# A four-pass graph kernel: a wait between two comparisons, halved sort exchanges, and another schedule for GpSimd's gathered rows

### What does this kernel compute?

```python
x = _layernorm(x + _L0_gnn_ref(x, edge_index, ...))            # attention: exp(leaky(a_src[src] + a_dst[dst])), segment sums
x = _layernorm(x + _L1_gnn_ref(x, ...))                        # segment_sum(feat[src] * ci[src], dst) * cj, then a product
x = _layernorm(x + _L2_gnn_ref(x, edge_index, edge_attr, ...)) # attention with edge features, 8 heads
x = _layernorm(x + _L3_gnn_ref(x, edge_index, ...))            # two graph convolutions
```

### What was edited?

Four parts. In the build, the second comparison of a chunk waits (semaphore `hot_half`) until the first has ended. In the sort, each exchange's minimum and maximum over the whole width become two of each over halves, with one wait behind the four. The units that the sync queue stores are spread otherwise: 30 in the sort instead of 28, none between the keys and the build instead of 4, one per body of the build (68) instead of two per three bodies (44), and so one per iteration of pass 0 (100) instead of ten per eight (122); the gathers start when the sources' indices are there (the iotas come after four units), and the loads of the sort's inputs are released earlier. The destinations are loaded in two transfers, of 96 and of 5 partitions, instead of one of 101.

```diff
@@ -31,6 +31,9 @@
 PB = 7
 PROJ_ITERS = NB // PB
 TILE_ROWS = TILES // 16
+DST_PARTS = ((0, TILE_ROWS // 16 * 16), (TILE_ROWS // 16 * 16, TILE_ROWS))
+IOTAS_AFTER = 4
+SOURCES = 2 + -(-NSC // 4)
 
 SB = -(-EDGES // (P * P))
 SORTED = SB * P
@@ -67,10 +70,10 @@
 BUILT = LBODIES * RING + 1
 MOVED = 16 * LBODIES + 16
 KEY_ONE = 0x3C000000
-KEPT_SORT, KEPT_KEYS, KEPT_LISTS = 28, 4, 4
-KEPT_BUILD = LBODIES // 3 * 2
+KEPT_SORT, KEPT_KEYS = 30, 4
+KEPT_BUILD = LBODIES
 KEYS_AFTER = KEPT_SORT + KEPT_KEYS
-KEPT_AHEAD = KEYS_AFTER + KEPT_LISTS + KEPT_BUILD
+KEPT_AHEAD = KEYS_AFTER + KEPT_BUILD
 MISS = 128.0
 KEPT = STEPS // (2 * GROUP)
 BIG = 1000.0
@@ -115,7 +118,7 @@
 SORT_TURNS, KEYS_IN = sort_turns()
 LTURNS = [(k, c, min(c + 8, LCOLS)) for k in range(2) for c in range(0, LCOLS, 8)]
 
-assert KEPT % 2 == 0 and KEPT_AHEAD % 2 == 0 and KEPT_BUILD % 2 == 0 and 2 * ITERS == KEPT and KEPT_AHEAD + (ITERS - 1) // 8 * 10 >= 2 * ITERS - 2
+assert KEYS_AFTER % 2 == 0 and LBODIES % 2 == 0 and ITERS % 2 == 1 and 2 * ITERS == KEPT == KEPT_AHEAD + ITERS - 1
 assert LISTS[-1][0] * P * P <= EDGES and MORE_LISTS % 2 == 0 and MORE_LISTS < W_LISTS and LIST_GROUPS < W_ROW and PAIRS < 4095
 assert TILES % 16 == 0 and NSC <= 16 and PROJ_ITERS * PB == NB and TILES * P >= EDGES
 
@@ -260,6 +263,7 @@
         s_counted = sem("s_counted")
         s_lcols = sems("s_lcols", 2)
         hot = sem("hot")
+        hot_half = sem("hot_half")
         bank_full = sems("bank_full", 8)
         bank_free = sems("bank_free", 8)
         chunk_moved = sems("chunk_moved", UNITS)
@@ -391,8 +395,10 @@
 
         @block.sync
         def _(sp):
-            sp.dma_start(tmp[0:TILE_ROWS, 0:16 * P // D + 1, :].rearrange("p a b -> p (a b)")[:, 0:16 * P].bitcast(I32),
-                         ins["dst"].rearrange("(p t) -> p t", p=TILE_ROWS)).then_inc(s_load_dst, 16)
+            dst_rows = ins["dst"].rearrange("(p t) -> p t", p=TILE_ROWS)
+            for a, b in DST_PARTS:
+                sp.dma_start(tmp[a:b, 0:16 * P // D + 1, :].rearrange("p a b -> p (a b)")[:, 0:16 * P].bitcast(I32),
+                             dst_rows[a:b, :]).then_inc(s_load_dst, 16)
             xv = ins["x"][0:(NB - 1) * P, :].rearrange("(w p) c -> p w c", p=P)
             sp.wait_ge(s_const, 1)
             sp.dma_start(xres[:, 0:NB - 1, :], xv).then_inc(s_load, 16)
@@ -468,20 +474,14 @@
                 sp.wait_ge(bank_free[BANKS_A - 1], n + 2)
                 sp.dma_start(alist[:, bass.ds(n * (CH * P), CH * P)], made[:, r, :]).then_inc(chunk_moved[r], 16)
 
-            for n in range(KEYS_AFTER, KEYS_AFTER + KEPT_LISTS):
-                keep_unit(n, n % 2)
-
             def store_body(i):
                 for r in range(RING):
                     store_chunk(r, sp.snap(i * RING + r))
 
-            with sp.Fori(0, KEPT_BUILD // 2, 1) as i:
-                for part in range(3):
-                    store_body(sp.snap(i * 3 + part))
-                    if part:
-                        keep_unit(sp.snap(i + (KEYS_AFTER + KEPT_LISTS) // 2), part - 1)
-            for n in range(KEPT_BUILD // 2 * 3 * RING, LBODIES * RING):
-                store_chunk(n % RING, n)
+            with sp.Fori(0, LBODIES // 2, 1) as i:
+                for part in range(2):
+                    store_body(sp.snap(i * 2 + part))
+                    keep_unit(sp.snap(i + KEYS_AFTER // 2), part)
             for r in range(RING):
                 sp.wait_ge(chunk_moved[r], MOVED)
 
@@ -500,19 +500,10 @@
             sp.wait_ge(s_ready, READY["listed"])
             for q in range(GROUPS):
                 load_rows(q, 0)
-            rounds = (ITERS - 1) // 8
-            with sp.Fori(0, rounds, 1) as k:
-                unit = 0
-                for b in range(8):
-                    load_body(sp.snap(k * 8 + (b + 1)))
-                    for _ in range(2 if b % 4 == 3 else 1):
-                        keep_unit(sp.snap(k * 5 + (KEPT_AHEAD // 2 + unit // 2)), unit % 2)
-                        unit += 1
-            for i in range(rounds * 8 + 1, ITERS):
-                load_body(i)
-                for n in range(KEPT_AHEAD + rounds * 10 + (i - rounds * 8 - 1), KEPT if i == ITERS - 1 else KEPT_AHEAD + rounds * 10 + (i - rounds * 8)):
-                    if n < KEPT:
-                        keep_unit(n, n % 2)
+            with sp.Fori(0, ITERS // 2, 1) as k:
+                for half in range(2):
+                    keep_unit(sp.snap(k + KEPT_AHEAD // 2), half)
+                    load_body(sp.snap(k * 2 + (1 + half)))
 
             def load_unit(u, w, more):
 
@@ -616,11 +607,12 @@
                                             bass.IndirectOffsetOnAxis(ap=mx_col[:, 0:1], axis=0)).then_inc(mx_gathered, 16)
                 pool.wait_ge(mx_chain, 4 * STEPS + 1)
 
-            pool.wait_ge(s_ready, READY["pass0"])
-            g.iota(pcol, [[P, LCOLS]], base=0, channel_multiplier=1, allow_small_or_imprecise_dtypes=True).then_inc(s_const, 1)
-            g.iota(v49, [[NB, NV]], base=NB, channel_multiplier=0, allow_small_or_imprecise_dtypes=True).then_inc(s_const, 1)
-            for a, b in ((0, MORE_AT), (MORE_AT, LS)):
-                g.iota(step_row[:, a:b], [[1, b - a]], base=0, channel_multiplier=0, allow_small_or_imprecise_dtypes=True).then_inc(s_const, 1)
+            def number_steps():
+                pool.wait_ge(s_ready, READY["pass0"])
+                g.iota(pcol, [[P, LCOLS]], base=0, channel_multiplier=1, allow_small_or_imprecise_dtypes=True).then_inc(s_const, 1)
+                g.iota(v49, [[NB, NV]], base=NB, channel_multiplier=0, allow_small_or_imprecise_dtypes=True).then_inc(s_const, 1)
+                for a, b in ((0, MORE_AT), (MORE_AT, LS)):
+                    g.iota(step_row[:, a:b], [[1, b - a]], base=0, channel_multiplier=0, allow_small_or_imprecise_dtypes=True).then_inc(s_const, 1)
 
             def gather_step_keys():
                 pool.wait_ge(s_lists, 112)
@@ -629,8 +621,10 @@
                     pool.indirect_dma_start(key_rows[:, c, :], None, key_dram,
                                             bass.IndirectOffsetOnAxis(ap=step_tile[:, c:c + 1], axis=0)).then_inc(s_steps, 16)
 
-            pool.wait_ge(s_table, TABLE_STORED[0])
+            pool.wait_ge(s_setup_dve, SOURCES)
             for n in range(KEPT):
+                if n == IOTAS_AFTER:
+                    number_steps()
                 if n == KEYS_AFTER:
                     gather_step_keys()
                 if n > 1:
@@ -1182,7 +1176,7 @@
             for s in chunk_moved:
                 dve.sem_inc(s, 16)
             dve.wait_ge(s_const, 10)
-            dve.wait_ge(s_load_dst, 16)
+            dve.wait_ge(s_load_dst, 16 * len(DST_PARTS))
             R = TILE_ROWS
             edge_dst = tmp[0:R, :, :].rearrange("p a b -> p (a b)")[:, 0:16 * P].bitcast(I32)
             chain(v.tensor_reduce(lmax[0:R, :], edge_dst.rearrange("p (t e) -> p t e", e=P), AX, ALU.max))
@@ -1261,6 +1255,9 @@
             chain(v.tensor_copy(drel_s[:, STEPS:], drel_s[:, 0:BODY]))
             for q in range(GROUPS):
                 make_onehots(q, q * GROUP)
+            chain(v.memset(sort_src[:, (SB - 1) * P:], 0))
+            chain(v.memset(sort_dst[:, (SB - 1) * P:], NO_NODE))
+            ready("sort")
             dve.wait_ge(s_wrap, 64)
 
 
@@ -1351,9 +1348,12 @@
                 def exchange(bit, n):
                     nonlocal side
                     old, new = (by_bits(key_bufs[k][:, 0:n * P], 1 << bit, 2) for k in (side, 1 - side))
-                    links[0] += 1
-                    v.tensor_tensor(new[:, :, 0, :], old[:, :, 0, :], old[:, :, 1, :], ALU.min).then_inc(chain_dve, 1)
-                    chain(v.tensor_tensor(new[:, :, 1, :], old[:, :, 0, :], old[:, :, 1, :], ALU.max))
+                    a = old.shape[1]
+                    for x, y in ((0, a // 2), (a // 2, a)) if a > 1 else ((0, a),):
+                        for half, pick_ in enumerate((ALU.min, ALU.max)):
+                            links[0] += 1
+                            v.tensor_tensor(new[:, x:y, half, :], old[:, x:y, 0, :], old[:, x:y, 1, :], pick_).then_inc(chain_dve, 1)
+                    dve.wait_ge(chain_dve, links[0])
                     side = 1 - side
 
                 def across(n):
@@ -1488,12 +1488,16 @@
                 for k in range(2):
                     dve.wait_ge(s_lcols[k], len(LTURNS) // 2)
 
-            def build_hot(r, first):
-                for cols_, ring in ((lo_cols, hot_lo), (d_cols, hot_d)):
+            def build_hot(r, first, nth):
+
+                def mark(cols_, ring):
                     pairs = cols_[:, bass.ds(first, CH)].rearrange("p (u h) -> p u h", h=2).unsqueeze(2).broadcast_to([P, CH // 2, P, 2])
-                    o = v.tensor_tensor(ring[:, r % 2, :, :, :], mid(iota2[:, :].rearrange("p (d h) -> p d h", h=2), CH // 2), pairs,
-                                        ALU.is_equal)
-                o.then_inc(hot, 1)
```

(22 more changed lines are left out.)

### Where does the old version spend its time?

One profiled execution on the slowest core, in us unless ns is written; L12 is line 12 of the kernel. 1 busy time (PEld: TensorE's weight loads), 2 busy tenths in 40 slices (PEclk: granted clock), 3 DMA queues, 4 the chain that ended last, 5 costly groups with the idle time before them and its releaser, 6 DMA issues.

```text
span 6729.2 us, 154648 instructions
## 1 busy us (share of the span) xinstructions
PE 5007.4 (74%) x41308; PEld 4289.7 (64%) x41309; DVE 4695.4 (70%) x13823; ACT 2263.4 (34%) x4082; POOL 3602.0 (54%) x3313
## 2 busy tenths in 40 slices
PE   2111555677888888399978888888888868998997
PEld 1111444567777777377767777777777757776776
DVE  5886788887888887866566666666666666665665
ACT  1000677754444454200044444444444431001000
POOL 3887888867777777000037777777777740000000
PEclk8555667665555555599989999999999978998998
DMA  3222667654444444288824444444444436885886
GB/s 69 59 60 57 242 240 260 255 165 141 139 137 140 139 137 135 64 268 267 261 84 118 118 117 118 118 118 118 118 118 117 118 84 210 268 268 172 267 268 205
DMA packets 758633, 1069.19 MB, mean 159 GB/s; under 512 B 346583, under 2 KB 488567, under 8 KB 758457
## 3 DMA queue, kind: packets, MB, share of 16 engines
q1 hardware_dynamic: 627358, 822.60, 37.8%
q0 software_dynamic: 131200, 245.76, 15.1%
HBM read 831.94 MB, written 235.96 MB: 159 GB/s over the span
## 4 chain that ended last, share of the span: by engine, by line
POOL 47%; PE 26%; issue 14%; DVE 10%; SPq 1%; ACT 1%; DMA 1%; DVEq 0%; POOLq 0%; ACTq 0%
POOL kept_rows L640 24%; POOL gath L650 23%; PE ps L851 14%; PE ps L869 10%; DVE qp L1355 2%; DVE qp L1356 2%; PE ps L679 1%; PE ps L752 1%; PE ps L668 1%; POOL tab L629 0%; SPq L399 0%; DVE tab L1655 0%; DVE tmp L1150 0%; DVE node L1154 0%; DVE node L1147 0%
## 5 line engine op out<-in xcount | busy, mean ns | idle before, releaser
L640 POOL DMA_INDIRECT kept_rows<-table,src_s x1616 | 1994.5, 1234 | 537.0 <-issue 511.5
L650 POOL DMA_INDIRECT gath<-table,src_s x1616 | 1537.9, 952 | 546.8 <-issue 492.5
L726 PE MATMUL ps<-msg,onehot_f 128*128 128x101 f32 (+1 forms) x6464 | 1296.5, 364 | 41.9 <-DVE msg L1535 20.8
L726 PEld LDWEIGHTS ps<-msg,onehot_f 128*128 128x128 f32 x6464 | 1152.8, 268 | 112.8 <-DVE msg L1535 95.2
L851 PE MATMUL ps<-qp,tab 128*128 128x288 bf16 x6120 | 844.0, 287 | 141.4 <-DVEq L1079 141.4
L960 ACT ACTIVATE onehot_f<-onehot 128x512 f32<-128x512 bf16 x808 | 888.6, 1100 | 0.0
L1620 DVE TENSOR_REDUCE msg<-ps 128x96 f32<-128x288 f32 x1473 | 664.4, 451 | 304.6 <-issue 163.3
L1108 DVE TENSOR_TENSOR acc<-acc,ps 128x101 f32 (+1 forms) x3232 | 824.1, 255 | 39.6
L851 PEld LDWEIGHTS ps<-qp,tab 128*128 128x128 bf16 x6120 | 600.3, 98 | 295.3 <-issue 142.1
L964 ACT ACTIVATE msg<-logit 128x16 f32<-128x16 f32 (+1 forms) x808 | 179.7, 222 | 1796.0 <-DVE logit L1737 1125.1
L700 PE MATMUL ps<-ident_bf,onehot 128*128 128x128 bf16 x3232 | 401.8, 264 | 493.5 <-DVE onehot L1087 472.1
(11 more groups left out here) (268 smaller groups left out, 6760.0 us busy)
## 6 DMA issues: line engine op xcount, KB each, us to landing
tab<-alist SPq DMA_DIRECT2D x612, 320.0 KB, 3.1
alist<-tmp SPq DMA_DIRECT2D x272, 512.0 KB, 3.6
tab<-alist SPq DMA_DIRECT2D x528, 256.0 KB, 3.2
fetch<-kept_rows SPq DMA_DIRECT2D x202, 400.0 KB
gath<-fetch SPq DMA_DIRECT2D x404, 200.0 KB
eattr<-in_edge_attr SPq DMA_DIRECT2D x1616, 48.0 KB
onehot_f<-alist SPq DMA_DIRECT2D x153, 288.0 KB, 3.0
onehot_f<-alist SPq DMA_DIRECT2D x132, 256.0 KB, 3.1
```

The lines of the kernel that those rows point to most:

```text
L640: pool.indirect_dma_start(kept_rows[:, n % 2, t, :], None, table[0], bass.IndirectOffsetOnAxis(ap=src_s[:, s:s + 1], axis=0)).then_inc(gat ...
L650: pool.indirect_dma_start(gath[:, q * GROUP + j, 0:2 * D], None, table[1], bass.IndirectOffsetOnAxis(ap=src_s[:, s:s + 1], axis=0)).then_i ...
L726: m = mm(ps[:, 6 + q % 2, t * PITCH:t * PITCH + width], onehot_f[:, q, t, :], source(t), start=True, stop=True)
```

### What were the times without the change?

| | |
|---|---|
| median of 3 runs | 6747.24 us (6730.69 to 6751.63) |
| profiled execution, time | 6731.0 us |
| profiled execution, span | 6729.2 us, mean TensorE clock 0.788 |
| busy in the span: PE / DVE / ACT / POOL | 5007.4 / 4695.4 / 2263.4 / 3602.0 us |
| sort exchanges | 151 to 533 us |
| build, comparisons | 658 to 1393 us |
| pass 0 | 1407 to 2740 us |
| GpSimd's rows for pass 0 | 133 to 2711 us |
| pass 2 | 3462 to 5496 us |

### What was predicted before the run?

GpSimd's row gathers were taken to pace the build and pass 0, through the store queue; 6747 - 40 (build) - 165 (pass 0) - 10 (start and sort, net) = 6532 us, predicted as 6535, range 6470 to 6825.

### Did it help?

The edit saved 3.3% of the run time.

The changed kernel takes 6519.02 us (median of 3, 6513.98 to 6523.48); the ratio to the kernel before is 0.9668, 95% interval [0.9652, 0.9684], so 228 us less. The prediction was 6535 us.

A forecast was written before the change was run, and what follows sets the result against it.

The forecast's parts named there:

- 40 were forecast: Build: a gather gets in at each comparison's end, a body takes 10.2 us, the build 695 us, 40 less.
- the forecast of the wait: Build: with the wait, ends within a chunk come about 1.24 us apart, a gather entering at each end, at 1.25 us.
- The rival: Build: one gather per chunk of 2.37 us, body 14.5 us, build 985 us, 250 more, whole 6820 us; chance of slower 0.38.
- 165 us less: Pass 0: with 100 units instead of 122, iteration falls from 13.3 to 11.6 us, where TensorE holds it; 165 us less.
- 28 us: Start: loading the destinations in 96 + 5 rows instead of 101 was estimated to save 28 us.
- 5 were forecast for the earlier key loads: Start: the earlier key loads save 5 us, on top of the split destination load.
- 23 us more for two more instructions per exchange: Sort: halved minima and maxima add two instructions to each of 153 exchanges, about 0.08 us each, 23 us back.
- the sum: Whole kernel: 6747 less 40 (build), 165 (pass 0) and net 10 (start and sort) gives 6532 us.

### Why was the prediction right?

**The main cause.** The kernel before ran its build and its first pass at the pace of GpSimd's indirect gathers, and a gather beside the build's comparisons took 1.97 us instead of 0.95. In 1100 us of pass 0 GpSimd was busy for 837 us and the rest was issue, so nothing held it up:

```profile
POOL kept_rows L640 <- issue: 263.6, 826, 2.1
```

The wait between a chunk's two comparisons removes the lengthening: 472 gathers instead of 305 in 600 us of the build, 0.95 us each on average instead of 1.67. With the wait alone taken out of the changed kernel it took 6736.9 us, 218 more than the changed kernel's 6519.0 and within 0.2% of the kernel before; 214 us of that lay in the build (892.1 us instead of 677.9).

**What the wait costs and buys.** From one chunk's first comparison to the next chunk's it is 2.27 us without the wait and 2.51 us with it. The longer chunk would be a loss of 65 us over 272 chunks, but it has room for two gathers of 0.95 + 0.30 = 1.25 us. Before, a gather ended 0.81 to 0.84 us after a comparison's end, and the next one began 0.30 us behind it: just before the next end (the ends are 1.13 us apart) and too late for it, so each gather took two comparisons. The prediction took a body of four chunks for 10.2 us and the build for 695 us; it was 10.0 us (4 x 2.51) and 678 us between the first and last start. From the build's first comparison to the first pass 53 us were saved where 40 were forecast.

**What the forecast of the wait had wrong.** It put the ends within a chunk 1.24 us apart, and they are 1.37 apart. That is 35 us more of VectorE's time over 272 chunks. It did not show in the total, because eight gathers need 10.0 us per body in any case and VectorE's four chunks came to just as much. That the two are equal was not foreseen: it is luck.

**The rival, and why it did not come.** It said that after the second comparison's end it stays 1.13 us to the next first one's, too short for a gather, so that only one gets in per chunk and the build takes 985 us. That spacing was indeed found, 1.14 us. But a gather that begins just before the first comparison's end now runs at full speed (the first ended at 1002.20 us, the gather started at 1002.19, the second comparison at 1002.35), and with that it also comes early enough for the second's end: it started at 1003.44, 0.13 us before that end. In the kernel before a gather stood to the comparisons in the same way as the first of these, except that the next comparison was already under way (it began at 1003.23), and it took 1.97 us:

```profile
1002.10 1.21 DVE L1494 TENSOR_TENSOR gath<-iota,tab 128x2048 bf16<-128x2048 bf16 x1
```

That comparison ended at 1003.31, the gather started at 1003.30. Over the whole build of the kernel before 243 gathers began 0 to 0.02 us before a comparison's end and took 1.95 to 1.98 us; in the changed kernel 255 began so, with the gap behind that end, and took 0.94 to 0.96. The gap need not be 0.15 us wide: at the first two and last two chunks of the build it is 0.03 us, and the two gathers of the changed kernel that began 0 to 0.02 us before such an end took 0.94 us as well. Whether the whole build would keep this pace with gaps of 0.03 us was not tried. What it is in a gather that waits for the end of a comparison no run shows. The Trainium skill, page "SBUF — State Buffer", section "Who interferes with whom", says that a VectorE instruction with both inputs in SBUF contends with a GpSimd instruction that reads SBUF, and also that `tensor_tensor` was not seen to stall DMA, which it explains, as inferred, by descriptor generation needing only the write interface. Here the comparisons have both inputs in SBUF and the gather takes its row numbers from SBUF, and a gather beside them took 1.97 us instead of 0.94. That agrees with the first statement; against the second, taken for these gathers, the measurement decides.

**The schedule.** 100 units instead of 122 in pass 0 were to bring its iteration from 13.3 to 11.6 us, 165 us less. It came to 1180.4 us over 101 iterations, 11.7 us each, 160 us less. The forecast named TensorE as what then holds it. In fact TensorE is 93% busy and VectorE 94%, and the waits point to VectorE: in 1000 us TensorE's weight loads wait 150 us for VectorE's tiles, while no wait of VectorE for another engine is listed. No run takes the two apart. The same saving stood in the run without the wait (1178.9 us), whose build gave it all back. With the wait alone on the old schedule the kernel took 6711.0 us, 34 less than before, and pass 0 stayed at 1345 us; GpSimd had the time there but no units to fill (207 us of waits for its stores in the build). The 228 us therefore belong to the two together: the schedule moves 20 units' gathers from pass 0 to the build and two to the sort, and the wait makes room for them in the build. Neither without the other gives more than 34 us: all of the change but the wait, the earlier start included, gave 8 us, which its interval does not tell from nothing. No run has the schedule and the wait without the other two parts.

**The start.** Loading 96 + 5 partitions was put at 28 us and was 29.5; put back to 101 alone it cost 24 us in the medians and 29.7 at the end of pass 0. From there to the sort's first exchange 6.6 us more were saved, where 5 were forecast for the earlier key loads; no run takes that part alone. In the profile of before this load moves at 26 GB/s, with less than a tenth of the 16 DMA engines' time busy while it is alone, and the same bytes land within 7 us when split. The Trainium skill, page "DMA: Bandwidth & Descriptors", section "Why a DMA increments its semaphore by 16 and not by 1", says that a DMA uses the largest number of engines up to 16 that divides the slowest dimension of both its sides. 101 is a prime, which gives one engine, and 96 gives 16; the trace agrees.

**The sort.** 23 us more for two more instructions per exchange were forecast: the exchanges took 403.0 us from the first to the last start instead of 380.8, 22 more. With whole minima and maxima put back alone the changed kernel took 6501.0 us, 18 less, and its first pass ended 7 us earlier. This part of the change is a loss, of 7 us by the time at which pass 0 ends and of up to 18 by the medians.

**What was not in the sum.** Behind pass 0, where nothing was changed, the profiled execution after was 15.9 us longer than that of before. 15 us of them lie between the start of the first streamed pass and the end of pass 2; in the 104 us around the projections the granted clock was 0.66 after and 0.74 before. The same stretch from pass 0 to the end lasted between 3981 and 3997 us in the profiled executions of the six kernels, which are alike there, and both ends of that range occur with the new schedule (3982 us with the whole minima and maxima), so it is spread of single runs; the medians, 228 us apart, are what the prediction is held against.

### What carries over to other kernels?

Where GpSimd issues indirect gathers beside VectorE, compare the gather's own period with the distance between VectorE's instruction ends: if it misses them by a little, each gather costs two instructions, and a gap between two instructions, though it makes VectorE's loop longer, can make the whole faster. Then move the gathers to where they have become free, for the wait without the new schedule gave 34 us of 228, and all the rest without the wait 8. Cutting VectorE's instructions in two for GpSimd's sake pays only where GpSimd is what the stage waits for; in the sort it was not, and it cost 7 to 18 us. Read which instructions stand behind a wait: what is computed for the next instruction there, such as an address, makes the gap longer.

### What did the runs show of the hardware?

A wait of VectorE for its own previous instruction opens a gap of two sizes. In the sort's chains the next instruction starts 0.03 us after the end (302.11 to 302.14 us in the kernel before). In the build's loop it is 0.14 to 0.15 us (911.53 to 911.68), whether GpSimd works or not. The same comparisons at the two chunks ahead of the loop, which wait for a constant and have fixed addresses, have 0.03 us (668.73 to 668.76), so the kind of instruction does not make the difference. In the loop a comparison's address depends on the loop's counter, and its line has register instructions in VectorE's queue:

```profile
L1495 DVEq FUSED_REGOPS  x536: 57/57/75, 647.8 to 1317.6; - x179
```

Two run for each of the 268 chunks in the loop. In the changed kernel's trace one of the two begins 0.04 us after the first comparison has ended, in all 268 gaps, takes 0.057 us, and the second comparison follows 0.05 us behind it. In the kernel before, both run while a comparison is still at work (0.13 and 0.26 us after the start of the one that began at 1002.10). So the 0.11 us that the gap has more than in the sort lie in this instruction and in the step from it to the comparison; the wait itself is over as soon as there. The wait placed behind this register instruction was not tried. Without a wait comparisons overlap by 0.08 us, and the same chain of two thus grew from 2.27 to 2.51 us.

A gather beside a comparison of the build ended 0.81 to 0.84 us after the comparison's end, whether it had begun 0.18 us before that end (and took 0.99 us) or 0.46 us before it (1.28 us). One that began 0 to 0.02 us before an end, with the next comparison already under way, lasted until as long after the next end.
